# Softmax denominators of an attention kernel: two sums of eight chunks a group instead of five, four of the adds made by accumulating DMAs

### What does this kernel compute?

```python
x = L0_attn_x                                  # (1, 2048, 512), f32
def attn(x, w_attn, w_out):                    # 16 heads of 32, one k and one v for all heads
    qkv = x @ w_attn.T
    q, k, v = jnp.split(qkv, [512, 544], axis=2)
    ...                                        # q into heads
    q = q * cos + _rotate(q) * sin
    k = k * cos + _rotate(k) * sin
    scores = jnp.einsum('bhqd,bkd->bhqk', q, k) * 32 ** (-0.5)
    attn = jax.nn.softmax(scores, axis=-1)
    out = jnp.einsum('bhqk,bkd->bhqd', attn, v)
    ...                                        # heads side by side
    return out @ w_out.T
x = x + _layernorm(attn(_layernorm(x), w_attn, w_out))
x = x + _layernorm(_layernorm(x) @ (w * scale[:, None]).T + bias)
```

### What does the change do?

Each group has two sums, of chunks 0 to 7 and 8 to 15. The first six chunks of a sum are added by GpSimd (five adds), the last two by accumulating DMAs that GpSimd issues, the second only once the first has landed; in the group before the last the final sum has one such DMA and one add more. GpSimd takes adds and transfers in the order of `ADD_ORDER`, where 1 marks the group before. A total follows each sum. The orders of the other engines are new, and `TOTAL_LAG` is 1. The arithmetic is the same but for the order of the additions.

```diff
--- before.py
+++ after.py
@@ -49,7 +49,7 @@
 UNITS = HG * UT * KB
 TURNED = UNITS + 1
 
-SUM_ENDS = [3, 6, 9, 12, 15]
+SUM_ENDS = [7, 15]
 SUMS = len(SUM_ENDS)
 SUM_STARTS = [0] + [end + 1 for end in SUM_ENDS[:-1]]
 
@@ -58,16 +58,20 @@
 
 
 
-STEPS = ("uusussuwusu", "ssuuswsu", "suussust", "susuussuwu",
-         "suussuwusu", "susutsusuu", "ssuwwusuus", "suswwwuss",
-         "suuuswwussu", "suutsussuu", "suwsususu", "sutsussuu",
-         "suswususu", "suwwTsussuu", "sustsusuu", "ssusws")
+STEPS = ("ssususu", "suussusuwuu", "ssuussu", "suwusususu",
+         "suwuussusuwuuu", "sssuwusuu", "sssuuwusuu", "ssusutusu",
+         "ssususu", "susususwww", "susussuu", "swwsuuss",
+         "suusuwusuus", "sususwwwsT", "ssuusws", "suuusstsu")
 PV_LAG = 4
-TOTAL_LAG = 2
+TOTAL_LAG = 1
+
+JOINS = 2
+ADD_ORDER = ((14, 1), (1, 0), (2, 0), (15, 1), (3, 0), (4, 0), (5, 0), (6, 0), (9, 0), (10, 0), (7, 0), (11, 0),
+             (12, 0), (13, 0))
 AHEAD = "".join(STEPS).partition("T")[2].count("u")
 
-LAST_STEPS = ("ssssww", "sssstw", "sssstw", "ssssw",
-              "ssssw", "ssssw", "ssssw", "ssssw",
+LAST_STEPS = ("ssssww", "ssssw", "ssssw", "ssssw",
+              "ssssw", "ssssw", "ssssw", "sssstw",
               "ssssw", "ssssw", "ssssww", "ssssw",
               "ssssw", "ssssw", "ssssw", "ssssw")
 LAST_END = 12
@@ -77,13 +81,13 @@
 
 
 
-REDUCE_STEPS = ("rrrrrrrrrrrrrrrrrrrrrrrrrSrrrrIr"
-                "DrrrrOrrrrrrrrrrrrrrrrrrrrrrNLrr"
+REDUCE_STEPS = ("rrrrrrrrrrrrrrrrrrrrrrrrrrrrrrrr"
+                "rrrrrrrrrrSIrrDrrrrrrrrrrrrrOrNL"
                 "rrrrrr")
 
 
-EXP_STEPS = ("eeeeeeeeeeeeeeeeeeeeeekeeeeeeeeo"
-                "eeeeeeeeeeeeeeeeeeeeeeeneeeeeeee"
+EXP_STEPS = ("eeeeeeeeeeeeeeeeeeeekeeeeeeeeeee"
+                "eeeeeeeeeeeeeeeeoeeeeeeeeeeneeee"
                 "eee")
 SCALE_AT = 5
 EARLY_UNITS = 2
@@ -225,6 +229,7 @@
         exp_done = sem("exp_done")
         pv_done = sem("pv_done")
         added = sem("added")
+        joined = [sem(f"joined{b}") for b in range(2)]
         last_added = sem("last_added")
         den_done = sem("den_done")
         o_taken = sem("o_taken")
@@ -288,19 +293,38 @@
         def adds_through(c):
 
 
-            i = sum_of(c)
-            return SUM_STARTS[i] - i + max(c - SUM_STARTS[i], 1)
-
-        ADDS = adds_through(KC - 1)
+            order = [k for k, back in ADD_ORDER if back == 0 and not joined_by_dma(0, k)]
+            return order.index(max(c, SUM_STARTS[sum_of(c)] + 1)) + 1
+
+        def joined_by_dma(g, c):
+
+
+            return SUM_ENDS[sum_of(c)] - c < (1 if g == NG - 2 and c > SUM_ENDS[0] else JOINS)
+
+        ADDS = sum(end - start - JOINS for start, end in zip(SUM_STARTS, SUM_ENDS))
+
+        def wait_joined(eng, g, c):
+
+            n = g * SUMS + sum_of(c)
+
+            before = JOINS * (n // 2) + JOINS - 1 - (SUM_ENDS[sum_of(c)] - c)
+            if g == NG - 2 and c == KC - 1:
+                before -= 1
+            eng.wait_ge(joined[n % 2], 16 * (before + 1))
 
         def wait_added(eng, g, c):
 
             if g < 0:
                 return
-            if g < NG - 1:
+            if g == NG - 1:
+                if c <= LAST_END:
+                    wait(eng, last_added, max(c, 1))
+            elif joined_by_dma(g, c):
+                wait_joined(eng, g, c)
+            elif joined_by_dma(0, c):
+                wait(eng, added, (g + 1) * ADDS + 1)
+            else:
                 wait(eng, added, g * ADDS + adds_through(c))
-            elif c <= LAST_END:
-                wait(eng, last_added, max(c, 1))
 
         def first_unit(k):
 
@@ -440,15 +464,22 @@
             nc.gpsimd.tensor_tensor(wout_lo[:], wout[:], wout_hi[:].bitcast(F32), ALU.subtract).then_inc(wout_split, 1)
             pool.wait_ge(wout_split, 2)
             pool.wait_ge(q_turned, TILES)
-            for g in range(NG - 1):
-                for i, (start, end) in enumerate(zip(SUM_STARTS, SUM_ENDS)):
-                    at = chunk_sum[:, (g * SUMS + i) % 2, :]
-                    for k in range(start + 1, end + 1):
-                        if k == start + 1:
-                            wait(pool, den_done, g * SUMS + i - 1)
-                        else:
-                            pool.wait_ge(added, g * ADDS + adds_through(k - 1))
-                        pool.wait_ge(exp_done, HG * (g * KC + k + 1))
+            for n in range(NG):
+                for k, back in ADD_ORDER:
+                    g = n - back
+                    if not 0 <= g < NG - 1:
+                        continue
+                    start = SUM_STARTS[sum_of(k)]
+                    b = (g * SUMS + sum_of(k)) % 2
+                    at = chunk_sum[:, b, :]
+                    if k == start + 1:
+                        wait(pool, den_done, g * SUMS + sum_of(k) - 1)
+                    else:
+                        wait_added(pool, g, k - 1)
+                    pool.wait_ge(exp_done, HG * (g * KC + k + 1))
+                    if joined_by_dma(g, k):
+                        nc.gpsimd.dma_start(at, probs[:, k % PRING, :], accum_op=ALU.add).then_inc(joined[b], 16)
+                    else:
                         nc.gpsimd.tensor_tensor(at, probs[:, start % PRING, :] if k == start + 1 else at,
                                                 probs[:, k % PRING, :], ALU.add).then_inc(added, 1)
 
@@ -583,7 +614,7 @@
                 c, h = divmod(n, HG)
                 if n == 3 * HG:
                     take(NG - 2)
-                if n == 7 * HG:
+                if n == 12 * HG:
                     round_att(NG - 2)
                 if n == SCALE_AT * HG:
                     act.wait_ge(scaled, 1)
@@ -785,11 +816,11 @@
                     dve.wait_ge(den_done, (NG - 1) * SUMS - 1)
                 else:
                     dve.wait_ge(last_added, k - 1)
-                if k == 3:
+                if k == 9:
                     spread(NG - 2)
                     invert(NG - 2)
                     divide(NG - 2)
-                if k == 8:
+                if k == 12:
                     finish_lo(NG - 2)
                 dve.wait_ge(exp_done, HG * ((NG - 1) * KC + k + 1))
                 nc.vector.tensor_tensor(at, probs[:, 0, :] if k == 1 else at, probs[:, k % PRING, :],
```

### What does the profiler show before the change?

One profiled execution on the slowest core, in us unless ns is written; L12 is line 12 of the kernel. 1 busy time (PEld: TensorE's weight loads), 2 busy tenths in 40 slices (PEclk: granted clock), 3 DMA queues, 4 the chain that ended last, 5 costly groups with the idle time before them and its releaser, 6 DMA issues.

```text
span 1081.5 us, 16177 instructions
## 1 busy us (share of the span) xinstructions
PE 1047.9 (97%) x5720; PEld 582.0 (54%) x5720; DVE 867.2 (80%) x1505; ACT 672.7 (62%) x1257; POOL 836.5 (77%) x238
## 2 busy tenths in 40 slices
PE   5999999999999999999999999999999999899995
PEld 5994545454545454545454544554545454347884
DVE  6989977878787888887878888878788888677775
ACT  4641267676767676766666767676757575765664
POOL 2342099999999999999999999999999999513443
PEclk9995599999999999999999999999999999999999
DMA  4240101010101010101010101010101010036531
GB/s 147 66 127 0 31 1 31 1 30 2 31 1 31 1 31 1 31 1 31 1 31 1 31 1 31 1 30 1 30 2 31 1 40 1 1 101 179 169 116 58
DMA packets 36472, 39.16 MB, mean 36 GB/s; under 512 B 5040, under 2 KB 22064, under 8 KB 36400
## 3 DMA queue, kind: packets, MB, share of 16 engines
q1 hardware_dynamic: 36400, 38.23, 12.3%
HBM read 12.78 MB, written 4.19 MB: 16 GB/s over the span
## 4 chain that ended last, share of the span: by engine, by line
PE 84%; DVE 8%; issue 4%; POOL 2%; ACT 1%; DMA 1%; SPq 0%; POOLq 0%; ACTq 0%; DVEq 0%
PE ps L947 23%; PE ps L888 23%; PE o_ps L956 21%; PE ps L849 9%; PE den_ps L964 7%; DVE max_part L654 3%; DVE chunk_sum L795 3%; DVE max_part L659 1%; PE ps L839 1%; POOL o_t L476 1%; PE o_ps L839 1%; DMA x_in<-x 1%; POOL x L471 0%; PE ps L935 0%; POOL wffn_lo L460 0%
## 5 line engine op out<-in xcount | busy, mean ns | idle before, releaser
L659 DVE TENSOR_REDUCE max_part<-ps 128x1 f32<-128x512 f32 x960 | 606.3, 683 | 133.2 <-PE ps L888 132.6
L573 ACT ACTIVATE probs<-ps 128x512 f32<-128x512 f32 x960 | 511.6, 597 | 242.4 <-PE ps L947 239.8
L452 POOL TENSOR_TENSOR chunk_sum<-chunk_sum,probs 128x2048 f32<-128x2048 f32 x90 | 415.1, 4613 | 7.1
L452 POOL TENSOR_TENSOR chunk_sum<-probs 128x2048 f32<-128x2048 f32 x75 | 344.7, 4596 | 76.7 <-ACT probs L573 41.9
L947 PE MATMUL ps<-q_op,k_op 98*128 98x512 f32 x1024 | 380.4, 413 | 1.8 <-ACT probs L573 1.2
L888 PE MATMUL ps<-k_op,q_op 96*128 96x512 f32 x960 | 361.8, 413 | 0.3
L947 PEld LDWEIGHTS ps<-q_op,k_op 98*128 98x128 f32 x1024 | 193.4, 190 | 147.3 <-ACT probs L573 100.8
L956 PE MATMUL o_ps<-probs,v_sb 128*32 128x512 f32 x2048 | 256.7, 601 | 0.0
L888 PEld LDWEIGHTS ps<-k_op,q_op 96*128 96x128 f32 x960 | 183.5, 191 | 125.3 <-DVE max_part L659 90.6
L956 PEld LDWEIGHTS o_ps<-probs,v_sb 128*32 128x32 f32 x2048 | 48.6, 108 | 111.5 <-issue 60.4
L964 PE MATMUL den_ps<-chunk_sum,ones 128*32 128x512 f32 x608 | 81.0, 604 | 2.1 <-POOL chunk_sum L452 2.1
(11 more groups left out here) (78 smaller groups left out, 755.3 us busy)
## 6 DMA issues: line engine op xcount, KB each, us to landing
q_op<-q_hi SPq DMA_DIRECT2D x128, 64.0 KB, 2.0
x_in<-x SPq DMA_DIRECT2D x16, 256.0 KB, 2.7
q_op<-q_lo SPq DMA_DIRECT2D x64, 64.0 KB, 2.0
att_t<-q_hi SPq DMA_DIRECT2D x16, 256.0 KB, 3.2
att_t<-q_lo SPq DMA_DIRECT2D x16, 256.0 KB, 3.4
xe_in<-x SPq DMA_DIRECT2D x16, 256.0 KB, 2.7
out<-o_t SPq DMA_DIRECT2D x16, 256.0 KB, 2.4
wqkv<-w_qkv_t SPq DMA_DIRECT2D x4, 288.0 KB, 4.8
```

What stands on the lines that cost most here:

```text
L452: nc.gpsimd.tensor_tensor(at, probs[:, start % PRING, :] if k == start + 1 else at, probs[:, k % PRING, :], ALU.add).then_inc(added, 1)
L573: nc.scalar.activation(probs[:, c % PRING, h * QB:(h + 1) * QB], ps[:, (HG * KC * g + n) % ROOMS, :], ACT.Exp, scale=SCALE).then_inc(exp_d ...
L659: nc.vector.tensor_reduce(max_part[:, k // KB, k % KB:k % KB + 1], unit_room((g - 1) * TURNED + k), AX.X, ALU.max).then_inc(mx_reduced, 1)
```

### How fast was the old version?

| | before |
|---|---|
| median of 3 runs | 1083.68 us |
| profiled execution, its time | 1083.31 us |
| its span | 1081.5 us |
| mean granted TensorE clock | 0.977 |
| PE busy | 1047.9 us (97%) |
| GpSimd (POOL) busy | 836.5 us (77%) |
| VectorE busy | 867.2 us (80%) |
| ScalarE busy | 672.7 us (62%) |
| window 203 to 266 us: PE, DVE, ACT, POOL busy | 63.00, 50.94, 40.34, 58.99 of 63 us |
| DMA share of that window, of the 16 engines | 0.06 |

### Did it help?

The edit saved 3.6% of the run time.

The changed kernel takes 1045.01 us (median of 4 runs, 1044.34 to 1045.52) against 1083.79 us for the kernel before in the same comparison: a ratio of 0.9644, 95% interval 0.9627 to 0.966. The profiled execution has a span of 1043.7 us, against 1081.5 us before.

What follows compares the result with a forecast made beforehand. The prediction took PE and GpSimd as both full in a 53.3 us group, both falling to about 50.5 us; about 15 groups of 2.8 us give 42 us, against some seam stalls: 1041 us, 8 times in 10 between 1027 and 1060.

Steps and rivals of the forecast that it cites:

- three totals a group less: On PE, three totals of 1.00 us each leave a group, taking PE from 53.3 to 50.3 us.
- The group's length: Between about 140 and 910 us, both engines' time per group of heads falls from 53.3 to about 50.5 us.
- 15 groups of 2.8 us: Over the repeated groups of heads, about 15 groups each save 2.8 us, giving 42 us.
- The stalls that it feared: At the group's seam, the maximum's small loads meet a 1 MB transfer; some stalls, no separate size given.
- two engines bound the kernel before: In each 53.3 us group, PE is busy throughout and GpSimd's eleven adds take 51.4 us, so both are full.
- 1 us each: On GpSimd, issuing four transfers a group costs an estimated 1 us each; with ten adds, 50.7 us a group.
- the transfer: Each 1 MB accumulating transfer takes some 5.5 us or more, its landing hidden behind two adds of 9.3 us.
- a small gain, from fewer changes between kinds of matmul: On PE, the new order takes a group a little below 50.3 us; no separate size given.
- The rival that did not come: Each issue holds GpSimd 2.5 us: groups of 56.7 us, kernel about 1134 us; chance of slower 0.07.

### Why was the prediction right, and where it was not?

**The main cause is TensorE's work on the totals.** It was forecast that three totals a group less, of 1.00 us each, would shorten a group by close to 3 us. With three of the five totals cut to 32 of 512 columns and nothing else changed, the kernel took 1053.01 us instead of about 1084: 31 of the 39 us of the whole change. Its group fell by 2.41 us, and three cut totals are worth 3 x 0.80 = 2.40 us by the timeline. The change takes them away whole; its group fell from 53.30 to 50.66 us. With one of GpSimd's adds cut as well, the kernel took the same 1053.03 us; its span is 7.9 us longer than the changed kernel's, by 3.1 us in the groups and 7.4 us in and behind the last group, less 2.6 us at the very end. The last group's own order changed too and was not tried alone, and the granted clock fell there to 0.50 for a while in the cut kernel and not in the changed one.

**The group's length was sized well.** About 50.5 us were forecast, 50.66 us came. The gain was put at 15 groups of 2.8 us, 42 us; the trace has 14 groups of 2.64 us, 1.1 us in the first group, 1.0 us lost before and 0.8 us gained behind: 37.8 us. The 0.8 us are a gain of 3.4 us between the last transpose and the last add, less 2.6 us behind that add. The forecast had neither; that they nearly cancel is luck. The 1045.01 us lie 4 us over the forecast of 1041 and inside its range of 1027 to 1060. The stalls that it feared where the maximum's small loads meet a 1 MB transfer did not show: these loads land in a median of 1.8 us before and after.

**Not foreseen: a price at the end.** Where GpSimd issues DMAs, the execution goes on for 5.1 or 5.2 us after the last add, in all four such kernels, with transfers of 1 MB or of 16 KB; in the six without them it is 2.5 or 2.6 us. The last output transfer lands 2.0 us after its issue all the same. What fills the time stays open.

**Wrong: that two engines bound the kernel before.** The prediction took GpSimd, with 51.4 of 53.3 us in adds, for a second bound. The eleven adds need about 50.9 us, as the last add of each sum takes 4.56 us to the next start and not 4.67. With one add a group all but taken away the kernel took 1083.58 us, ratio 0.9997 (0.9987 to 1.0006); its GpSimd only waited longer for totals, 83.6 us instead of 32.3 between 140 and 870 us. With that cut on top of the cut totals it took 1053.03 us, no less than without it. GpSimd was full because its sum's buffer comes free at TensorE's pace. It was near a bound, not one: with a group under about 50.9 us, eleven adds would have become one.

**Why the DMAs are there all the same.** Two sums need 14 adds. With all of them on GpSimd the kernel took 1255.13 us, 64.8 us a group. The four DMAs carry four adds of 4.67 us for about 0.95 us of GpSimd each (an estimated 3.8 us for four; the prediction had put them at 1 us each, with no row behind it). That keeps GpSimd, with 0.6 us of holes in 50.51 us, just inside TensorE's group. With adds of 32 columns in the DMAs' place GpSimd got holes of 43.3 us in all, and a group was 50.61 us instead of 50.66 us; of the 5.2 us by which the span of that kernel is shorter, 0.8 us lie in the groups and 2.5 us behind the last add.

**Mis-sized: the transfer.** It was estimated at 5.5 us or more from small copies; it landed in 7.2 us (6.9 to 10.0). The trace before has two plain copies of 1 MB, the loads of two weights, that land in 5.2 and 5.0 us, so the estimate was close for a copy. That did no harm, since two adds, 9.3 us, lie between two transfers of a sum: with 32 columns in place of 2048 the landing was 2.1 us and the kernel 1044.08 us, hardly told apart from 1045.01. The Trainium skill, DMA: Bandwidth & Descriptors, section "Anatomy of one DMA — SWDGE (gpsimd) path", has 2.0 us plus the bytes over 436 GB/s for a DMA issued by GpSimd, an estimated 4.4 us for this one; the 7.2 us measured here, for one that adds, are what counts. For 16 KB it comes to an estimated 2.0 us, and the transfers of 32 columns, which add too, landed in 2.1 us. The same page, section "Rules for kernel authors", asks to wait for the earlier DMA's semaphore before another writes the bytes that an accumulating one works on; the change does so, and no run here tries without.

**Not foreseen: how much the order carries.** The prediction read the new order as a small gain, from fewer changes between kinds of matmul. It is no gain of its own in the groups: the group of 50.66 us is 0.36 us longer than 53.3 less 3.0 us, and the group of 50.89 us with the former order and three cut totals, less the 0.60 us that these still hold TensorE, would be 50.29 us. But it is what lets the gain come through. With TensorE's former interleaving and two totals left where two of the five had stood, the kernel took 1144.27 us; TensorE waited 13 times for a transfer's landing, up to 3.7 us. With the two totals moved to their new places as well it took 1096.56 us, still 1% slower than before the change, with ScalarE held up 12 times by slots of `probs` that a transfer was still reading. A chunk added by DMA is free 7.2 us after its issue, and its total can't start sooner; an order made for adds of 4.6 us doesn't know that. How much of the 51.6 us that this kernel takes more than the changed one is due to those slots, to TensorE's waits for VectorE and to a granted clock of 0.97 instead of 1.00 stays open.

**The rival that did not come.** For a slower kernel, of 1134 us, each issue would have had to hold GpSimd for 2.5 us; its record is 0.87 us, and the next add starts 0.61 us after it.

### What carries over to other kernels?

An engine that is busy for 94% of a loop can be one that only keeps pace: take one unit of work from each full engine in turn, and see which one moves the time. Work that runs beside the bound can be moved to DMAs at the price of their issue, if their landing is hidden behind other work; here 18.7 us of adds a group became 3.8 us. Such a move changes when buffers come free and sums are whole, so the consumers have to be placed anew: the same work with TensorE in its old order was 99 us slower. Issuing DMAs from GpSimd can also have a price that is paid once, here 2.6 us at the end.

### What did the runs show of the hardware?

- An accumulating DMA of 1 MB, SBUF to SBUF (128 x 2048 f32), landed 6.9 to 10.0 us after its issue, median 7.2 us; with 128 x 32 elements, 2.1 us. The issue was 0.87 us of GpSimd for either.
- With DMAs issued by GpSimd the execution went on for 5.1 or 5.2 us after its last add (four kernels), without them for 2.5 or 2.6 us (six kernels).
- GpSimd starts its next add 0.61 us after such an issue, while the record of the issue still runs; that add then takes 4.88 us instead of 4.59.
- 0.49 of the DMA engines' time in use in the window of 300 to 500 us (0.05 before) did not lengthen GpSimd's adds: the second add behind an issue took 4.61 us, against 4.59 or 4.60 before.
- Eight ones-matmuls of 512 columns into 32 partitions each hold PE for 1.00 us, of 32 columns for 0.20 us.
- Between 300 and 500 us the granted clock was 1.00 with PE busy 199.42 of 200 us, 0.97 with 195.59, 0.95 with 190.35 and 0.88 with 181.39. Waits alone do not settle it: with PE busy 157.21 of 160 us, between 140 and 300 us of the kernel that took 1096.56 us, it was 1.00.
